# Fetching the experts' rows back earlier, mixing one tile per item, and Q ahead of V in the second attention

**Trace summary.** How to read it: one execution, slowest core, us unless ns; L and a number is a source line. 1 busy time by engine, 2 the same in 40 slices (tenths; PEclk the granted TensorE clock), 3 DMA queues, 4 the chain that set the end, 5 groups by cost and what they waited for, 6 DMA issues and landing times. The chain is left out here.

```text
span 1540.2 us, 26065 instructions
## 1 busy us (share of the span) xinstructions
PE 1307.3 (85%) x8947; PEld 1068.2 (69%) x8947; DVE 1036.1 (67%) x2769; ACT 821.1 (53%) x1992; POOL 458.4 (30%) x568
## 2 busy tenths in 40 slices
PE   5899999999996039889999937799899899995886
PEld 4677777777776028789999925578678677763554
DVE  4687787787774314445555437877877877787776
ACT  4456666666662115556666524356456556655663
POOL 2633223223231430012222127423223222222352
PEclk9999999999996559999999969799999999998787
DMA  6440000000003134545566232000000000002000
GB/s 140 115 141 1 1 15 1 1 2 1 2 1 117 52 102 152 205 169 212 212 216 216 106 103 64 6 1 15 15 1 15 15 1 1 1 2 62 8 21 28
DMA packets 60666, 97.86 MB, mean 64 GB/s; under 512 B 27037, under 2 KB 50490, under 8 KB 54554
## 3 DMA queue, kind: packets, MB, share of 16 engines
q1 hardware_dynamic: 48634, 53.62, 11.3%
q0 software_dynamic: 8112, 41.91, 7.7%
q10 hardware_dynamic: 3792, 0.67, 0.3%
HBM read 83.86 MB, written 19.45 MB: 67 GB/s over the span
## 5 line engine op out<-in xcount | busy, mean ns | idle before, releaser
L670 POOL TENSOR_TENSOR att_probs<-att_probs,att_rsum 128x384 f32<-128x384 f32 x320 | 217.1, 700 | 584.7 <-DVE att_rsum L919 584.0
L769 ACT ACTIVATE att_probs<-att_s,att_negmax 128x256 f32<-128x256 f32 (+3 forms) x512 | 264.8, 527 | 183.4 <-DVE att_negmax L914 183.3
L1154 PE MATMUL att_ring<-ident,att_probs 128*128 128x128 f32 x1280 | 177.9, 281 | 26.4 <-DVE att_pT L938 10.0
L1594 PE MATMUL ex_y<-g_w,ex_a 128*128 128x256 f32 x736 | 190.6, 382 | 0.0
L1154 PEld LDWEIGHTS att_ring<-ident,att_probs 128*128 128x128 f32 x1280 | 137.8, 142 | 69.6 <-issue 40.3
L1496 ACT ACTIVATE ex_a<-ex_h,g_small 128x256 f32<-128x256 f32 x184 | 87.4, 475 | 179.7 <-PE ex_h L1581 177.8
L1532 DVE TENSOR_TENSOR ex_w_lo<-g_w,ex_w_hi 128x512 fp32r<-128x512 f32 x92 | 101.7, 1108 | 101.7 <-ACT ex_w_hi L1488 98.1
L1171 PE MATMUL att_ring<-att_pT,att_v 128*64 128x256 f32 (+1 forms) x1536 | 154.2, 350 | 0.0
L781 ACT ACTIVATE att_pT<-att_ring 128x512 f32<-128x512 f32 (+1 forms) x192 | 98.2, 555 | 87.5 <-PE att_ring L1154 87.5
L1581 PE MATMUL ex_h<-ex_t_hi,ex_w_hi 128*128 128x256 f32 x368 | 136.8, 372 | 2.3 <-DVE ex_t_lo L1526 2.3
L1594 PEld LDWEIGHTS ex_y<-g_w,ex_a 128*128 128x128 f32 x736 | 128.1, 192 | 10.3
(11 more groups left out here) (305 smaller groups left out, 3072.9 us busy)
## 6 DMA issues: line engine op xcount, KB each, us to landing
g_w<-in_L_ffn_fc_w SPq DMA_DIRECT2D x16, 1024.0 KB, 5.6
ex_rows<-sent_rows SPq DMA_DIRECT2D x23, 256.0 KB, 5.9
made_rows<-ex_y SPq DMA_DIRECT2D x23, 256.0 KB, 2.4
x_sb<-in_x SPq DMA_DIRECT2D x4, 512.0 KB, 6.0
out<-x_sb SPq DMA_DIRECT2D x4, 512.0 KB, 2.9
sent_rows<-in_x SPq DMA_DIRECT2D x1, 1792.0 KB, 24.5
c_rows<-in_ctx SPq DMA_DIRECT2D x3, 512.0 KB, 6.1
g_small<-small_rows SPq DMA_DIRECT2D x8, 134.0 KB, 5.8
```

What stands on the lines that cost most here:

```text
L670: pool.tensor_tensor(prob_tile(j, h), prob_tile(j, h), rsum[:, j, h:h + 1].to_broadcast([P, width[j]]), ALU.mult).then_inc(pool_norm_ready, 1)
L769: act.activation(prob_tile(j, h), s_ps[i % 2][:, h, 0:width[j]], ACT.Exp, bias=negmax[:, j, h:h + 1], accum_out=sums[:, j, h:h + 1], scale ...
L1154: last = pe.transpose(bank_of("T", n, q)[:, P * s:P * s + P], prob_tile(j, h)[:, P * t:P * t + P], m.ident[:, :])
L1594: last = pe.matmul(y_ps[j % 2][:, i, :], a_sb[:, n % RING, cols], raw2[:, j % 2, s, :], start=(s == 0 and i == 0), stop=(s == NF - 1), ski ...
```

**Starting point.**

| what | before |
|---|---|
| median of 3 runs | 1542.12 us |
| the profiled execution | 1541.94 us |
| its span | 1540.2 us |
| TensorE matmul busy | 1307.3 us (85%) |
| VectorE busy | 1036.1 us (67%) |
| ScalarE busy | 821.1 us (53%) |
| GpSimd busy | 458.4 us (30%) |
| second attention, start to the last sum of its output | 895.5 to about 1389 us |

**Task.**

```python
x = x + _L0_xattn_ref(_layernorm(x), ctx_1024, ...)   # 16 heads of 64, causal, scores 512 x 512 in each batch
x = x + _L0_ffn_ref(_layernorm(x), ...)               # top 2 of 8 experts, 256 -> 1024 -> 256, gelu
x = x + _L1_xattn_ref(_layernorm(x), ctx_1024, ...)   # 16 heads of 64, scores kept where |i - j| <= 128
x = x + _L1_ffn_ref(_layernorm(x), ...)               # an adapter picked for each batch

# _L0_ffn_ref, its sum over the experts:
for e in range(8):
    hdn = _layernorm(xf, ln_w[e], ln_b[e])
    y = gelu(hdn @ fc1_w[e] + fc1_b[e]) @ fc2_w[e] + fc2_b[e]
    out = out + y * comb[:, e:e + 1]                   # comb is zero but for the two chosen experts
```

**Modification.**

- The buffer of the fetched rows and its semaphores move to a class `Returned` that spans the experts' stage and the second attention. After the last store of the experts' stage has landed, GpSimd issues there, ahead of the stage's end, the eight indirect DMAs of the first batch. The second attention issues none at its start but those of the second batch's first tile.
- Later batches are fetched and mixed one tile in each item: fetched in item 7 of the batch before and in items 0 to 2, mixed in items 0 to 3, with the aggregation in item 3.
- The statistics of a finished batch move from item 1 to item 6, in both attentions. In the first attention the statistics of the coming batch move from item 1 to item 0.
- At the start of the second attention the two transposes of the normalised rows and Q come ahead of the four units of V, on TensorE and on ScalarE.

```diff
+class Returned:
+    def __init__(self, sb, sem, made):
+        self.rows, self.made = sb("back", [P, 2, TPB, D], F32), made
+        self.gathered = [sem(f"gathered{t}") for t in range(TPB)]
+
+    def gather(self, pool, m, b, t):
+        tile = TPB * b + t
+        for choice in range(2):
+            pool.indirect_dma_start(self.rows[:, choice, t, :], None, self.made,
+                                    bass.IndirectOffsetOnAxis(ap=m.slot[:, choice, tile:tile + 1], axis=0)) \
+                .then_inc(self.gathered[t], 16)
+
+    def wait(self, eng, b, t):
+        eng.wait_ge(self.gathered[t], 32 * (b + 1))
...
-    GATHER_AT, MIX_AT = (0, 1), (2, 3)
+    STATISTICS_AT, AFTER_AT = 0, NP - 2
...
-            jobs += [("K", 0)] + [("V", unit) for unit in range(TPB)] + [("UT", 0, 0), ("UT", 0, 1), ("Q", 0)]
+            jobs += [("K", 0), ("UT", 0, 0), ("UT", 0, 1), ("Q", 0)] + [("V", unit) for unit in range(TPB)]
...
                 if first:
                     make_constants(pool, m, const_step, const_ready)
                     pool.wait_ge(const_ready, 1)
+                root_of(0)
                 if returning:
-                    gather(0, range(TPB))
-                root_of(0)
+                    gather(1, 0)
                 for n in range(N):
                     b, p = divmod(n, NP)
-                    if p == (MIX_AT[1] + 1 if returning else UT_AT[0] - 2) and b + 1 < B:
+                    if p == (TPB if returning else UT_AT[0] - 2) and b + 1 < B:
                         root_of(b + 1)
...
-                    if returning and b + 1 < B and p in GATHER_AT:
-                        gather(b + 1, range(2 * GATHER_AT.index(p), 2 * GATHER_AT.index(p) + 2))
+                    if returning and b + 1 < B and p + 1 < TPB:
+                        gather(b + 1, p + 1)
+                    elif returning and b + 2 < B and p == NP - 1:
+                        gather(b + 2, 0)
...
+                def mix_of(b, t):
+
+                    tile = TPB * b + t
+                    row = m.x[:, tile, :]
+                    back.wait(dve, b, t)
+                    dve.scalar_tensor_tensor(row, back.rows[:, 0, t, :], m.weight[:, 0, tile:tile + 1], row,
+                                             ALU.mult, ALU.add).then_inc(x_half, 1)
+                    dve.wait_ge(x_half, tile + 1)
+                    dve.scalar_tensor_tensor(row, back.rows[:, 1, t, :], m.weight[:, 1, tile:tile + 1], row,
+                                             ALU.mult, ALU.add).then_inc(x_mixed, 1)
+                    dve.wait_ge(x_mixed, tile + 1)
+                    chain.inc(dve.bn_stats(m.bn[:, tile, :], row))
...
-                    if p == 1 and b >= 1:
+                    if p == AFTER_AT and b >= 1:
                         after_batch(b - 1)
                     if b + 1 < B:
                         if returning:
-                            if p in MIX_AT:
-                                g = MIX_AT.index(p)
-                                mix_of(b + 1, range(2 * g, 2 * g + 2))
+                            if p < TPB:
+                                mix_of(b + 1, p)
+                                if p == TPB - 1:
+                                    aggregate(b + 1)
...
-                        elif p == UT_AT[0] - 3:
+                        elif p == STATISTICS_AT:
                             if first:
                                 dve.wait_ge(rows.x_loaded[b + 1], 16)
                                 statistics_of(b + 1)
...
                 if returning:
                     k_of(0)
-                    for unit in range(TPB):
-                        v_of(unit)
                 ut_of(0, 0)
                 ut_of(0, 1)
...
                 q_of(0)
+                if returning:
+                    for unit in range(TPB):
+                        v_of(unit)
...
                 pool.wait_ge(y_stored[0], 16 * ((NBLOCK + 1) // 2))
                 pool.wait_ge(y_stored[1], 16 * (NBLOCK // 2))
+                for t in range(TPB):
+                    back.gather(pool, m, 0, t)
```

More of the change, by code:

```diff
@@ L422, in __init__, with attention @@
         self.bo_loaded = sem("bo_loaded")
-def attention(nc, m, tag, w_dram, wo_dram, biases, blocks_of, mask, rows=None, after_loads=None, made=None):
+class Rows:
+    def __init__(self, sem, sb, x_dram, ctx_dram, bo_dram):
+        self.x_dram, self.ctx_dram, self.bo_dram = x_dram, ctx_dram, bo_dram
+        self.c = sb("c_rows", [P, TPB, D], F32)
+        self.bo = sb("bo", [P, D], F32)
+        self.x_loaded, self.c_loaded = ([sem(f"{n}_loaded{b}") for b in range(B)] for n in ("x", "c"))
+        self.bo_loaded = sem("bo_loaded")
+def attention(nc, m, tag, w_dram, wo_dram, biases, blocks_of, mask, rows=None, after_loads=None, back=None):
     first = rows is not None
-    returning = made is not None
+    returning = back is not None
     N = B * NP
@@ L519, in attention @@
         z_hi, z_lo = sb("z_hi", [P, S], F32R), sb("z_lo", [P, S], F32R)
-        back = sb("back", [P, 2, TPB, D], F32) if returning else None
         s_ps = [ctx.enter_context(nc.psum_tensor(f"{tag}_s{i}", [P, 2, BANK], F32)) for i in range(2)]
@@ L538, in attention @@
         o_done, x_added = sem("o_done"), sem("x_added")
-        gathered = [sem(f"gathered{t}") for t in range(TPB)] if returning else None
         x_half, x_mixed = sem("x_half"), sem("x_mixed")
@@ L685, in add_bo, with gather @@
                         pool.tensor_tensor(m.x[:, t, :], m.x[:, t, :], rows.bo[:, :], ALU.add).then_inc(bo_added, 1)
[L687 to L695, removed]
+                def gather(b, t):
+                    pool.wait_ge(x_mixed, TPB * (b - 1) + t + 1)
+                    back.gather(pool, m, b, t)
                 if first:
@@ L953, in after_batch, with aggregate @@
                     statistics_of(b)
[L955 to L975, removed]
+                def mix_of(b, t):
[9 more added lines that the diff above has]
+                    chain.inc(dve.bn_stats(m.bn[:, tile, :], row))
+                def aggregate(b):
+                    chain.wait()
+                    for t in range(TPB * b, TPB * b + TPB):
+                        chain.inc(dve.bn_aggr(m.mv[:, t, :], m.bn[:, t, :]))
+                    chain.wait()
+                    variance_of(b)
                 if first:
@@ L984, in _ @@
                     unit_lo_of(2)
-                    mix_of(0, range(TPB))
+                    for t in range(TPB):
+                        mix_of(0, t)
+                    aggregate(0)
                 else:
@@ L1389, in _, with experts @@
                 last.then_inc(ranked, 1)
-def experts(nc, m, g):
+def experts(nc, m, g, back):
     RING = 4
@@ L2058, in program @@
                       rows, lambda sp: send_tables(sp, a, tables_ready))
-        with ExitStack() as inner:
+        with ExitStack() as returning:
+            back = Returned(lambda n, shape, dtype: returning.enter_context(nc.sbuf_tensor(n, shape, dtype)),
+                            returning.enter_context(cleared_semaphores(nc)), a["made"])
+            inner = returning.enter_context(ExitStack())
             inner_sb = lambda n, shape, dtype: inner.enter_context(nc.sbuf_tensor(n, shape, dtype))
@@ L2066, in program @@
             gates(nc, m, g)
-            experts(nc, m, g)
-        attention(nc, m, "att1", [column_major(a["L1_xattn_W" + n]) for n in "qkv"], lambda half: wo1[half], None,
-                  banded, m.banded_mask, made=a["made"])
+            experts(nc, m, g, back)
+            inner.close()
+            attention(nc, m, "att1", [column_major(a["L1_xattn_W" + n]) for n in "qkv"], lambda half: wo1[half], None,
+                      banded, m.banded_mask, back=back)
         with ExitStack() as inner:
```

**Outcome.** New time over old: 1.0102, so slower.

The changed kernel takes 1558.06 us (median of 4 runs, 1556.86 to 1559.69), the kernel before 1542.61 us (4 runs). The ratio is 1.0102, 95% interval 1.0083 to 1.0121: slower by about 1%.

The account below looks back on a forecast made before the run. Bounds: the last store and GpSimd's reaching the barrier, the wait for normalised rows at the attention's start, VectorE's additions in the items. Sum 10 + 5 + 1 - 4 = +12, so 1554 us; range 1543 to 1564.

Parts of the forecast that it names:

- Gathers ahead of the barrier: End of the experts' stage: eight gathers, each holding GpSimd 0.95 + 0.30 us, put off the second attention by about 10 us.
- The rival: Boundary and items: gathers fall into idle time, spreading removes about 6 us per batch; near 1532 us; faster given 0.10.
- Nothing gained at the start of the attention: Start of second attention: gathers cost nothing there before, VectorE being busy until 908.5 us; moving them buys almost nothing.
- V behind Q: Start of second attention: Q starts as before, V takes 6.5 to 7 us, about 1.5 hidden, leaving 5 us.
- The mix of single tiles and the extra barrier: Second attention: a single tile's chained operations add about 0.5 us, the extra barrier as much.
- Spreading VectorE's work over more items: Attention items: gains 1 us for each of three batches in the second, 0.5 us in the first; together 4 to 5.

**Why the prediction was right.**

The forecast was 1554 us, slower by 12, and measured were 1558.06 against 1542.61 us, slower by 15.5. The main cause, shown by runs in both directions, is where two pieces of work were put. Eight gathers of GpSimd stand now ahead of a barrier that all engines wait at; that part alone, put into the kernel before, made it slower by 0.64% (0.38 to 0.89%; 7.1 us by the medians). The four units of V stand now between Q and the first scores instead of in a wait of TensorE; that part alone made it slower by 0.37% (0.22 to 0.52%; 6.2 us by the medians). With both undone and the rest of the change kept, the kernel took 1542.24 against 1542.42 us.

- **Gathers ahead of the barrier: forecast 10 us, measured 10.4 in the stretch.** The step multiplied one gather's 1.25 us (0.95 us and 0.30 us of issue) by eight. The stretch from the last sum of the experts' output to the next stage's first weight load grew from 10.56 to 21.00 us, and was 10.56 us again when only the gathers went back. The rival was that they fall into time that is idle anyway. All other engines are idle there, but GpSimd is the one they wait for: it waits for the last store, issues, and only then reaches the barrier. In the total the gathers' part is less sharply measured: by the medians it is 7.1 us put in alone, 6.4 us taken out of the changed kernel, and 10.2 us taken out where V had been put back too.
- **Nothing gained at the start of the attention: right.** VectorE first makes the low halves of three weights, and only then mixes the rows. With the gathers early and nothing else changed, the first scores came 28.82 us after the first weight load instead of 29.23.
- **V behind Q: forecast 5 us, measured 6.3 at the start when nothing else was changed.** The mechanism was right. V takes 6.7 us ahead of the scores, 1.6 us of it hidden in the wait for Q's low half, which leaves 5.1. The forecast also had Q start as before, and that was wrong. V had raised TensorE's clock ahead of the transposes. With V gone from there TensorE is idle for 12 us at a granted clock of 0.50, each group of four transposes takes 1.1 us instead of 0.63, and Q starts 1.0 us later after the first weight load (25.9 instead of 24.9 us). The Trainium skill says in TensorE: Matmul & The Clock Gate, section What's actually happening, that the engine's clock depends on how busy it has lately been; the transposes at 1.11 us behind the wait and at 0.63 us behind V agree.
- **The mix of single tiles and the extra barrier: forecast 0.5 us each, measured 1.0 and 0.4.** Tile by tile, each addition waits for the one ahead of it. With V ahead of Q, the first scores then come 30.19 us after the first weight load instead of 29.23, and with the gathers early 29.84 instead of 28.82. In the changed kernel the early gathers give 0.4 us of it back. The way from the last statistics to the adapters' stage grew from 3.12 to 3.51 us.
- **Spreading VectorE's work over more items: forecast a gain of 4 to 5 us. This step failed, in the first batch above all.** It was 1 us for each of three batches in the second attention and 0.5 us in the first. In the trace of the changed kernel two of the three batches do gain about 1 us, but the first loses 3.0 us (131.3 instead of 128.4 us for its eight items). There GpSimd still splits weights, and four items instead of two carry a piece of the mix: items 1 to 3 took 20.9, 20.0 and 20.5 us in the changed kernel and 14.8, 21.1 and 21.3 us before. With V ahead of Q they took 19.2, 18.2 and 21.1 us, and the batch 128.3 us, no more than before. In the timed total little of a gain is left. With both other parts undone, the spreading stands against the single-tile mix and the extra barrier alone; forecast were together 3 us less, and measured 0.2 us less, with a ratio of 0.9997 (0.9982 to 1.0012, that is from 2.8 us less to 1.9 us more). As an estimate, with the measured 1.0 and 0.4 us of the two costs set against it, the spreading gave about 1.6 us. With the statistics moved alone the ratio was 0.9994 (0.9981 to 1.0007).

That the total came so near is in part luck. From the first scores to the last statistics the forecast was 3 us less and the trace has 3.5 us more. Some 4 us of that miss were made up in the same trace by stages that the forecast did not count on: the first attention was 3.3 us shorter, where some 1.5 were forecast (2.6 us is the difference of the means over all eight traces), and two stages whose code is the same were 1.1 and 1.3 us shorter.

What stays open is why V behind Q costs more beside the single-tile mix than beside the two-tile mix. From first scores to last statistics it takes 467.6 and 467.8 us in the two traces with V behind Q and the single-tile mix, 461.8 us in both with V ahead and the single-tile mix, and 464.1 to 464.5 us in three with the two-tile mix, with V in either place and the statistics where they were. So about 5.9 us repeat in two pairs of traces. The largest pieces are the first batch, 3.0 us, and 2.5 us in the very last item, where the same 24 matmuls took 4.53 us at a granted clock of 0.51 and 2.38 us at 1.00. What makes the clock fall there was not found. Part of it comes back behind the attention: the adapters' stage took 151.5 us in both traces with V ahead and the single-tile mix, and 146.9 and 144.1 us in the two with V behind Q. Its code is the same in all eight, in which it took 144.1 to 151.5 us. In the medians V behind Q costs 5.6 or 9.5 us beside the single-tile mix, with the gathers early or not, and so a few us of the total can't be put down to one part.

**What to carry to other kernels.**

Work moved ahead of a barrier is hidden only if its engine is not the last to reach it; look who arrives last, and what its first instruction behind its own wait is. Before moving work out of the way of a chain, look whether it stood in a wait: there it was free, and behind the chain's next step it costs its whole length, and a wait left empty can also leave TensorE at its low clock for what comes next. Splitting an addition into smaller pieces gains only each item's slack, here about 1 us in a batch of some 110 us, lost 3.0 us in the first batch, and gave nothing that the timed total shows.

**What the runs showed of the hardware.**

- The end of the experts' stage is slow: 7.5 us pass from the landing of the last store (read from the first gather, 2.3 us behind the issue of the store) to the next stage's first weight load, in which the profile has no row of any engine. The end of the second attention has 1.3 us between the last VectorE row and the next stage. With the gathers in it, the same gap was 8.3 us behind the last of them. What it consists of was not tried.
- A gather's row of 0.95 us is not its transfer: from issue to landing it took 2.7 to 4.6 us, median 2.9 (the view of the tile, kernel before). The Trainium skill says in Perfetto Trace Analysis, section DMA Instruction — SWDGE (GPSIMD), that the row of such a DMA ends when its descriptors are written and not when the data are there; the trace agrees.
- TensorE went from its full clock to its low one over two pauses: in the changed kernel it paused for 2.97 us and for 2.90 us, with 1.4 us of matmuls between the two. Matmuls that took 0.28 us between the pauses (granted clock 1.00) took 0.41 us behind the second (0.50).
